# Attention over paged keys: scores of every second head from rounded parts, and a longer pipeline

### What does this kernel compute?

```python
q = rope(rmsnorm(x @ Wq.T))              # 32 heads of 128
k = rope(rmsnorm(x @ Wk.T)); v = x @ Wv.T  # 8 heads of 128
k_all = concat([k_cache[block_table], k]); v_all = concat([v_cache[block_table], v])
scores = einsum('bqhd,bkhd->bhqk', q, k_all) * SCALE
probs = softmax(where(valid, scores, -1e30))
x = x + einsum('bhqk,bkhd->bqhd', probs, v_all) @ Wo.T
x = x + einsum('bct,bcd->bdt', x, weights[condition])
```

### What does the change do?

A unit whose number is even (`EVERY = 2`) gets its scores from rounded parts. GpSimd rounds the head's keys to `k_hi`, VectorE subtracts to get `k_lo`; ScalarE and VectorE do the same for the queries of the even units of a group of four. TensorE then makes three products (high by high, high by low, low by high) for each half of 272 keys. Odd units keep the float32 matmuls. The pipeline becomes one unit longer (transposes of u-4, values of u-5); `prob` and its small companions have eight slots, `pn` keeps four. ScalarE's exponential moves ahead of its evacuations in a step.

```diff
@@ attend, buffers
-        NS = 4
+        NS, NPN = 8, 4
+        k_hi = sb("k_hi", [P, 2, KEYS], F32R)
+        k_lo = sb("k_lo", [P, 2, KEYS], F32R)
+        q_hi = sb("q_hi", [P, 2, GROUP // EVERY, P], F32R)
+        q_lo = sb("q_lo", [P, 2, GROUP // EVERY, P], F32R)
-        pn = sb("pn", [P, NS, KEYS])
+        pn = sb("pn", [P, NPN, KEYS])
@@ TensorE
-                    if h == 0:
-                        wait(pe, k_in[par], trips(u) * (16 * PLACES))
-                        wait(pe, q_in[par], trips(u) * 16)
+                    if rounded(u):
+                        wait(pe, klo_done, splits(u, 1))
+                    if u.slot(GROUP) == 0:
+                        wait(pe, qlo_done, groups(u, 1))
                     wait(pe, max_done, u.n(-1))
+                    if rounded(u):
+                        qh, ql = (t[:, groups_slot(u), u.slot(GROUP) // EVERY, :] for t in (q_hi, q_lo))
+                        for half in range(2):
+                            ks = slice(half * HALF, (half + 1) * HALF)
+                            kh, kl = k_hi[:, part_slot(u), ks], k_lo[:, part_slot(u), ks]
+                            out = SP_[u.slot(2)][:, half, 0:HALF]
+                            nc.tensor.matmul(out, qh, kh, start=True, stop=False)
+                            nc.tensor.matmul(out, qh, kl, start=False, stop=False)
+                            mm = nc.tensor.matmul(out, ql, kh, start=False, stop=True)
+                    else:
...
-                v = u.back(3)
+                v = u.back(4)
...
-                w = u.back(4)
+                w = u.back(5)
@@ ScalarE
+            def round_queries(g):
+                par, h = (g.j // HK) % 2, g.j % HK
+                if h == 0:
+                    wait(act, q_in[par], trips(g) * 16)
+                wait(act, s_done, g.n(-GROUP))
+                nc.scalar.copy(q_hi[:, groups_slot(g), :, :], group_queries(par, h)).then_inc(qhi_done, 1)
...
+                g = u.back(-GROUP)
+                if g.slot(GROUP) == 0 and g.within(UNITS):
+                    round_queries(g)
@@ GpSimd
-                x = u.back(GATHER_LAG)
+                if u.within(UNITS) and rounded(u):
+                    par, h = (u.j // HK) % 2, u.j % HK
+                    landed = [(k_in[par], trips(u) * (16 * PLACES))] if h == 0 else []
+                    waits(pool, pool_passed, landed + [(s_done, u.n(-2 * EVERY + 1))])
+                    nc.gpsimd.tensor_scalar(split_out(k_hi, u), head_keys(par, h), 1.0, 1.0, ALU.mult, ALU.mult).then_inc(khi_done, 1)
+                x = u.back(GATHER_LAG + 2)
...
-                v = u.back(4)
+                v = u.back(6)
@@ VectorE
+                if u.within(UNITS) and u.slot(GROUP) == 0:
+                    split_queries(u)
+                if u.within(UNITS) and rounded(u):
+                    par, h = (u.j // HK) % 2, u.j % HK
+                    wait(dve, khi_done, splits(u, 1))
+                    nc.vector.tensor_tensor(split_out(k_lo, u), head_keys(par, h), split_out(k_hi, u).bitcast(F32), ALU.subtract).then_inc(klo_done, 1)
                 v = u.back(2)
...
-                    waits(dve, dve_passed, masked + [(s_done, v.n(1)), (pn_done, v.n(-3))])
+                    waits(dve, dve_passed, masked + [(s_done, v.n(1)), (pn_done, v.n(-7))])
...
-                w = u.back(3)
+                w = u.back(4)
```

More of the change, by code:

```diff
@@ L38 @@
 GROUP = 4
+EVERY = 2
 TOK = B * S
@@ L613, in attend @@
         scale_moved, first_split = sem("scale_moved"), sem("first_split")
+        khi_done, klo_done, qhi_done, qlo_done = sem("khi_done"), sem("klo_done"), sem("qhi_done"), sem("qlo_done")
         s_done, mask_done, max_done, bias_done = sem("s_done"), sem("mask_done"), sem("max_done"), sem("bias_done")
@@ L643, in trips, with splits, rounded @@
             return u.per(TRIP, plus)
-        def places(h):
-            return slice(1 - h % 2, 1 - h % 2 + NPG)
+        def splits(u, plus=0):
+            return u.per(EVERY, plus)
+        def rounded(u):
+            return u.slot(EVERY) == 0
         def places(h):
@@ L654, in attend, with scores, halves, part_slot @@
         AT = 512 - FIRST * PSIZE
-        def scores(i):
-            return SP_[i].rearrange("p a c -> p (a c)")[:, AT:AT + KEYS]
+        def scores(u):
+            if rounded(u):
+                return SP_[u.slot(2)][:, :, 0:HALF]
+            return SP_[u.slot(2)].rearrange("p a c -> p (a c)")[:, AT:AT + KEYS].rearrange("p (a c) -> p a c", a=2)
+        def halves(ap):
+            return ap.rearrange("p (a c) -> p a c", a=2)
+        def part_slot(u):
+            return (u.j // EVERY) % 2
+        def head_keys(par, h):
+            return k_raw[:, par, places(h), h * PSIZE:(h + 1) * PSIZE]
+        def split_out(buf, u):
+            return buf[:, part_slot(u), :].rearrange("p (n c) -> p n c", c=PSIZE)
+        def group_queries(par, h):
+            return q_raw[:, par, h * P:(h + GROUP) * P].rearrange("p (e c) -> p e c", c=P)[:, 0:GROUP:EVERY, :]
         block = s.ctx.enter_context(nc.Block())
@@ L685, in _ @@
                     sp.wait_ge(sh.attn_in, ATTN_IN)
-                    wait(sp, s_done, before(1))
+                    if EVERY == 1:
+                        wait(sp, qlo_done, before(GROUP))
+                        wait(sp, klo_done, before(1))
+                    else:
+                        wait(sp, s_done, before(1))
                     load_fresh(nc, sh, kq_f, par, b)
@@ L700, in step @@
                     par, h = (u.j // HK) % 2, u.j % HK
-                    if h == 0:
-                        wait(pe, k_in[par], trips(u) * (16 * PLACES))
-                        wait(pe, q_in[par], trips(u) * 16)
+                    if rounded(u):
+                        wait(pe, klo_done, splits(u, 1))
+                    if u.slot(GROUP) == 0:
+                        wait(pe, qlo_done, groups(u, 1))
                     wait(pe, max_done, u.n(-1))
[L705 to L709, removed]
+                    if rounded(u):
+                        qh, ql = (t[:, groups_slot(u), u.slot(GROUP) // EVERY, :] for t in (q_hi, q_lo))
[6 more added lines that the diff above has]
+                            mm = nc.tensor.matmul(out, ql, kh, start=False, stop=True)
+                    else:
+                        first, cols = places(h).start, slice(h * PSIZE, (h + 1) * PSIZE)
+                        out = SP_[u.slot(2)].rearrange("p a c -> p (a c)")[:, AT:AT + KEYS]
+                        for at, many in ((0, FIRST), (FIRST, NPG - FIRST)):
+                            mm = nc.tensor.matmul(out[:, at * PSIZE:(at + many) * PSIZE], q_raw[:, par, h * P:(h + 1) * P],
+                                                  k_raw[:, par, first + at:first + at + many, cols], start=True, stop=True)
                     mm.then_inc(s_done, 1)
-                v = u.back(3)
+                v = u.back(4)
                 if v.within(UNITS):
@@ L718, in step @@
                     for c in range(4):
-                        tr = nc.tensor.transpose(TPa[:, c * P:(c + 1) * P], pn[:, v.slot(NS), at + c * P:at + (c + 1) * P], ident[:, :])
+                        tr = nc.tensor.transpose(TPa[:, c * P:(c + 1) * P], pn[:, v.slot(NPN), at + c * P:at + (c + 1) * P], ident[:, :])
                     tr.then_inc(pt_done, 1)
                     if v.slot(2) == 1:
-                        at = (v.slot(NS) - 1) * KEYS + CACHED
+                        at = (v.slot(NPN) - 1) * KEYS + CACHED
                         both = pn[:, :, :].rearrange("p u c -> p (u c)")[:, at:at + 2 * S]
                         nc.tensor.transpose(TPf[0:2 * S, 0:P], both, ident[:, :]).then_inc(ft_done, 1)
-                w = u.back(4)
+                w = u.back(5)
                 if w.within(UNITS):
@@ L746, in step @@
                                          start=False, stop=True, skip_group_check=True).then_inc(fpv_done, 1)
-            run(pe, step, 4)
+            run(pe, step, 5)
         @block.scalar
         def _(act):
-            def step(u):
+            def round_queries(g):
[4 more added lines that the diff above has]
+                nc.scalar.copy(q_hi[:, groups_slot(g), :, :], group_queries(par, h)).then_inc(qhi_done, 1)
+            round_queries(Unit(0, 0))
+            def step(u):
+                if u.within(UNITS):
+                    wait(act, bias_done, u.n(1))
+                    nc.scalar.activation(prob[:, u.slot(NS), :], prob[:, u.slot(NS), :], ACT.Exp,
+                                         bias=nbias[:, u.slot(NS):u.slot(NS) + 1], scale=q_scale[:, bass.ds(u.n(), 1)],
+                                         accum_out=total[:, u.slot(NS):u.slot(NS) + 1]).then_inc(exp_done, 1)
+                g = u.back(-GROUP)
+                if g.slot(GROUP) == 0 and g.within(UNITS):
+                    round_queries(g)
                 v = u.back(3)
@@ L766, in step @@
                         ev.then_inc(fresh_evac, 1)
[L767 to L771, removed]
```

(21 more changed lines are left out.)

### What does the profiler show before the change?

How to read it: one execution, slowest core, us unless ns; L and a number is a source line. 1 busy time by engine, 2 the same in 40 slices (tenths; PEclk the granted TensorE clock), 3 DMA queues, 4 the chain that set the end, 5 groups by cost and what they waited for, 6 DMA issues and landing times. The chain is left out here.

```text
span 1168.9 us, 25261 instructions
## 1 busy us (share of the span) xinstructions
PE 1138.0 (97%) x6608; PEld 958.7 (82%) x6608; DVE 631.3 (54%) x1635; ACT 652.7 (56%) x1433; POOL 576.2 (49%) x663
## 2 busy tenths in 40 slices
PE   7988999999979999999999999999999999999998
PEld 5866788888858888888888888888888887888885
DVE  6299998888853343434444444344443444554555
ACT  4344555555557777777777777777777774000000
POOL 0178899889945555545555555545555551000000
PEclk9999999999989999999999999999999999999999
DMA  6555333442268888787879788887879763463421
GB/s 236 203 175 171 109 118 117 148 130 82 90 201 282 267 285 278 266 279 261 289 249 305 251 282 269 272 280 264 283 261 299 247 221 100 135 188 113 135 80 72
DMA packets 202167, 242.36 MB, mean 207 GB/s; under 512 B 18835, under 2 KB 166803, under 8 KB 200724
## 3 DMA queue, kind: packets, MB, share of 16 engines
q1 hardware_dynamic: 182162, 174.70, 46.9%
q0 software_dynamic: 18432, 67.12, 16.8%
q10 hardware_dynamic: 1538, 0.13, 0.1%
HBM read 202.04 MB, written 39.85 MB: 207 GB/s over the span
## 5 line engine op out<-in xcount | busy, mean ns | idle before, releaser
L861 DVE CUSTOM_DVE_ANT_0 prob<-scores,mask 128x544 f32<-128x544 f32 x256 | 185.5, 725 | 362.1 <-PE scores L708 356.6
L813 POOL TENSOR_SCALAR pn<-prob,rtotal 128x544 f32<-128x544 f32 x256 | 190.9, 746 | 232.1 <-DVE rtotal L869 201.1
L708 PE MATMUL scores<-k_raw,q_raw 128*128 128x288 f32 (+1 forms) x1024 | 279.9, 397 | 4.7 <-DVE top_s L861 2.6
L738 PE MATMUL outT<-pT,v_raw 128*128 128x128 f32 x2048 | 270.3, 275 | 0.0
L738 PEld LDWEIGHTS outT<-pT,v_raw 128*128 128x128 f32 x2048 | 248.8, 192 | 0.0
L769 ACT ACTIVATE prob<-prob,nbias,q_scale 128x544 f32<-128x544 f32 x256 | 215.3, 841 | 48.3 <-DVE nbias L873 44.4
L708 PEld LDWEIGHTS scores<-k_raw,q_raw 128*128 128x128 f32 x1024 | 181.8, 193 | 63.0 <-issue 32.1
L757 ACT COPY pT<-probsT 128x512 f32<-128x512 f32 x256 | 150.2, 587 | 113.8 <-PE probsT L719 103.4
L177 POOL DMA_INDIRECT v_raw<-in_v_c,row_now x128 | 140.3, 1096 | 38.4 <-issue 25.5
L477 POOL TENSOR_TENSOR o_raw<-o_raw,v_raw 128x256 f32<-128x256 f32 x160 | 142.3, 909 | 27.4 <-ACT o_raw L436 26.9
L719 PE MATMUL probsT<-ident,pn 128*128 128x128 f32 x1024 | 153.9, 273 | 0.0
(11 more groups left out here) (98 smaller groups left out, 1412.6 us busy)
## 6 DMA issues: line engine op xcount, KB each, us to landing
k_raw<-in_kT SPq DMA_DIRECT2D x512, 128.0 KB
kq_fresh<-o_raw SPq DMA_DIRECT2D x80, 256.0 KB, 2.3
q_raw<-kq_fresh SPq DMA_DIRECT2D x32, 512.0 KB, 4.5
heads_out<-o_out SPq DMA_DIRECT2D x32, 384.0 KB
o_raw<-heads_out SPq DMA_DIRECT2D x6, 2048.0 KB, 9.5
wo_raw<-in_w_all SPq DMA_DIRECT2D x11, 1024.0 KB, 5.5
k_raw<-kq_fresh SPq DMA_DIRECT2D x64, 128.0 KB
wo_raw<-in_woT SPq DMA_DIRECT2D x8, 1024.0 KB, 11.6
```

What stands on the lines that cost most here:

```text
L708: mm = nc.tensor.matmul(out[:, at * PSIZE:(at + many) * PSIZE], q_raw[:, par, h * P:(h + 1) * P], k_raw[:, par, first + at:first + at + ma ...
L738: mm = nc.tensor.matmul(out, v_raw[:, par, c, hd], pT[:, w.slot(2), c * P:(c + 1) * P], start=(c == 0 and w.slot(GROUP) == 0), stop=False, ...
L813: nc.gpsimd.tensor_scalar(pn[:, v.slot(NS), :], prob[:, v.slot(NS), :], rtotal[:, v.slot(NS):v.slot(NS) + 1], 1.0, ALU.mult, ALU.mult).the ...
L861: nc.vector.tensor_tensor_reduce(prob[:, p4, :], scores(v.slot(2)), mask[:, places(h).start * S:places(h).start * S + KEYS], 1.0, -3e38, A ...
```

### What were the times without the change?

| what | before |
|---|---|
| median of three runs | 1170.93 us |
| the profiled execution, its own time | 1171.02 us |
| its span in the profile | 1168.9 us |
| TensorE matmul busy (PE) | 1138.0 us, 97% |
| VectorE, ScalarE, GpSimd busy | 631.3, 652.7, 576.2 us |
| mean granted TensorE clock | 0.996 of full speed |
| PE in 460 to 620 us | 160.00 us busy, 1083 records |
| VectorE, ScalarE, GpSimd in the same 160 us | 65.58, 119.90, 83.91 us |
| share of time the DMA engines are busy there | 0.83, 271 GB/s |

### What happened to the run time?

Change in run time: +2.8%.

The changed kernel took 1204.51 us (median of 4 runs, 1198.52 to 1208.85) against 1171.03 us before: ratio 1.0282, 95% interval 1.0237 to 1.0328. It is slower by 33.5 us, where 1156 us was forecast.

What follows compares the result with a forecast made beforehand. TensorE, without a gap between about 340 and 970 us, was taken to bound the kernel: 1171 us, less 18 for shorter scores, plus 3 for filling and draining, gave 1156 us, range 1144 to 1174.

Steps and rivals of the forecast that it cites:

- the landing of the pages: Ahead of GpSimd's rounding: pages issued until 601.2 land perhaps 3 us later, wanted 5 to 6 us before scores at about 611.
- the way to the slow side: GpSimd waiting for late key pages holds back the next normalised probabilities, giving 1178 us; chance of slower 0.13.
- The loss behind a late landing: TensorE waiting 0.7 us for GpSimd in each of 32 batches, so that 22 us come back.
- All stay below a step: Added passes on GpSimd (0.37 us a unit), VectorE and ScalarE stay below a step of some 2.4 us, off the path.
- The extra unit of lag: One more unit of lag in the pipeline gives GpSimd, VectorE and ScalarE room for their added passes; no size given.
- The gain of TensorE: Scores of 128 of 256 units: six matmuls, 0.78 us, replace 0.92 us of float32 products; 18 us less.
- The filling and draining: One more pipeline step to fill and drain, with a rounding ahead of the first score: 3 us set against the gain.

### Why was the prediction wrong?

**The main cause.** The kernel went from 1171.03 to 1204.51 us because GpSimd, which works in order, now waits for a batch's key pages some ten microseconds before TensorE needs them, ahead of the normalising pass and the gathers that TensorE needs sooner. With only the first head of each batch rounded from a constant tile, so that GpSimd asked two units later, and with all passes and transfers kept (the true keys of that head left out), the kernel took 1162.7 us: 41.8 us came back, and TensorE's idle time ahead of the transposes fell from 28.7 to 0.3 us. With the rounding put behind the normalising pass on GpSimd, and nothing else changed, it took 1171.05 us, with 7.0 us of that idle time left.

**The step that failed: the landing of the pages was taken as a side risk.** The forecast estimated that the pages land 3 us after the last issue, that GpSimd wants them 5 to 6 us before the scores, and gave this case 1178 us as the way to the slow side. The trace after shows the last landing about 6.0 us after the last issue (593.77 to 599.72; 6.0 us is also the median of 26 batches), and GpSimd at its wait from 595.48, ten microseconds before the scores at 605.43. The mechanism was named, but both of its distances were too short. The sum then took it as absent. It should have stood in the main case: by the forecast's own figures the pages landed at 604.2 and were wanted at 605 to 606, which leaves 0.8 to 1.8 us, no more than one or two passes of GpSimd at 746 ns.

**The loss behind a late landing was mis-sized.** It was put at 0.7 us a batch, for the slow side alone. From the kernel whose first head did not wait to the changed one it is 41.8 / 32 = 1.3 us a batch. Its parts, by runs: the wait without the rounding pass and the subtraction cost 9.3 us in a float32 kernel with the same pipeline (1180.81 against 1171.47 us); the subtraction on VectorE, which starts as soon as the rounding ends and so meets the very normalising pass that is late, cost 13.7 us (1190.85 us with a sixteenth of it). If the parts add up, about 19 us are left. They fit the rounding pass itself, 0.65 us x 32 = 21 us, which stands between the landing and the normalising pass; no run took this pass away alone, so that share is an estimate and not shown.

**"All stay below a step" was true and did not help.** The forecast held the added work of GpSimd, VectorE and ScalarE against a step of 2.4 us. The step before is 2.5 us (642.6 us from the first scores to the last, 255 steps), and after the change GpSimd is 58% busy, VectorE 65%, ScalarE 55%. But a mean share says nothing of an engine that stands at a wait in the middle of its order: TensorE's waits for the normalised probabilities fell at about one place per batch of eight units (21 of them for 23 stands of GpSimd from 460 to 940 us).

**Contention had no term in the forecast, and by itself it is no cause.** GpSimd's normalising pass went from 746 to 890 ns, where the forecast kept it as it was. In the kernel whose first head did not wait it was 981 ns, and TensorE's idle time ahead of the transposes was 0.3 us; only behind the late wait did the subtraction cost its 13.7 us. The Trainium skill, SBUF — State Buffer, section "Who interferes with whom", says that a VectorE instruction with two SBUF inputs contends with a GpSimd instruction that reads SBUF, and that the order of issue decides which of the two is held up. The traces agree for this pair: a normalising pass begun at 600.48, inside a subtraction that ran from 600.39 to 601.11, took 1.23 us, and with the subtraction cut to a sixteenth the mean was 760 ns.

**The extra unit of lag gave no room.** In float32 with the long pipeline alone the time was 1171.47 us, the same as before within 0.12%. The order in the kernel tells why it gave no room: on GpSimd unit u is rounded ahead of the normalising pass of unit u-6, whose transposes TensorE makes two steps before the scores of u. GpSimd reached that place 10 us before the scores, some four steps ahead.

**The gain of TensorE was there, and near the forecast in size, in part by luck.** The forecast had six matmuls at 0.130 us in place of 0.92 us for the float32 scores, 0.14 us a head and 18 us in all. In the changed kernel the second and later matmuls follow each other by 0.12 to 0.13 us, as said, but the first takes 0.21 us, so a rounded head takes 0.84 us in the median and this part gives only 0.08 us. Another 0.08 us came from a place that the forecast did not look at: rounded scores start 0.81 us after the value products ahead of them, float32 scores 0.89 us after. Together that is 0.16 us x 128 = 20 us. The filling and draining was put at 3 us: in the kernel whose first head did not wait the first scores start at 334.0 instead of 330.4 us, and the output projection starts 11.6 instead of 10.2 us after the last scores, 5 us in all. 1171 - 20 + 5 = 1156 would be the forecast's own time. That kernel took 1162.7 us. Of the difference, 4.1 us are TensorE's idle time ahead of its transposes and value products, and some 3 us stay open.

### What carries over to other kernels?

When an engine that works in order gets a new first pass over loaded data, the load is wanted at that engine's lead, not at the consumer's: compare the landing time with the moment at which the engine reaches the wait, and ask which of its later instructions the critical engine needs first. Place such a pass behind whatever is needed sooner; here the turn of two passes on a half-idle engine was worth 33.5 us. A busy share of 58% does not show that an engine has room, since the room may lie on the wrong side of a wait.

### What did the runs show of the hardware?

- The last of a batch's sixteen key pages (128 KB each) landed about 6.0 us after its issue, by the end of GpSimd's wait (median of 26 batches, 5.1 to 7.1 us). In the batch shown the DMA engines were busy 97% of the time while the pages were issued (585 to 594 us) and 77% from then to the landing.
- The first of six float32r matmuls of 272 columns took 0.21 us until the next one began, the others 0.12 to 0.13 us (605.43, 605.64, 605.76). Ahead of float32 scores the value products took 0.89 us from their start to that of the scores, ahead of these rounded ones 0.81 us.
- The mask of a batch (a VectorE pass over 512 columns, L933) took 1.90 us when GpSimd's passes ran beside it, though it began before both of them, and they were not stretched:

```profile
606.07 1.90 DVE L933 TENSOR_SCALAR mask<-key,seq_f 128x512 f32<-128x512 f32 x1
...
606.34 0.73 POOL L878 TENSOR_SCALAR pn<-prob,rtotal 128x544 f32<-128x544 f32 x1
...
607.03 0.65 POOL L861 TENSOR_SCALAR k_hi<-k_raw 128x544 fp32r<-128x544 f32 x1
```

  Its median before was 486 ns; in the changed kernel it was 1852 ns over 23 passes from 460 to 940 us. TensorE did not wait for it in this batch, and no run isolates it.
- The same stand of GpSimd for the pages (98.3 and 89.5 us from 460 to 940 us) went with a loss of 41.8 us where the rounding pass and the subtraction followed it and 9.3 us where they did not: the length of a wait on one engine does not tell what it costs.
